# A reordered prologue, and partitions renumbered so that h is loaded by one DMA, in a two-layer pairwise-product kernel

**Trace summary.** How to read it: one execution, slowest core, us unless ns; L and a number is a source line. 1 busy time by engine, 2 the same in 40 slices (tenths; PEclk the granted TensorE clock), 3 DMA queues, 4 the chain that set the end, 5 groups by cost and what they waited for, 6 DMA issues and landing times.

```text
span 1386.8 us, 18961 instructions
## 1 busy us (share of the span) xinstructions
PE 1356.8 (98%) x6276; PEld 484.4 (35%) x6276; DVE 1180.0 (85%) x389; ACT 546.8 (39%) x1427; POOL 1189.4 (86%) x420
## 2 busy tenths in 40 slices
PE   5799999999999999999999999999999999999998
PEld 1233333333333333333333333333333333333332
DVE  7588988888988889888889888888888888888875
ACT  2334344434344344344344444343443443443432
POOL 6588989888888889898889898988888888888983
PEclk9899999999999999999999999999999999999999
DMA  9656655655656666566566556566566555565520
GB/s 349 166 165 188 195 168 171 181 168 177 200 158 181 173 171 192 182 172 181 155 191 191 172 171 185 160 178 200 165 173 180 179 177 186 169 185 161 162 72 1
DMA packets 59269, 240.95 MB, mean 174 GB/s; under 512 B 9718, under 2 KB 9974, under 8 KB 55030
## 3 DMA queue, kind: packets, MB, share of 16 engines
q1 hardware_dynamic: 51446, 228.69, 55.8%
q10 hardware_dynamic: 7808, 12.07, 3.0%
HBM read 228.66 MB, written 12.06 MB: 174 GB/s over the span
## 4 chain that ended last, share of the span: by engine, by line
PE 96%; DMA 2%; DVE 1%; SPq 0%; ACT 0%; ACTq 0%; issue 0%
PE acc L477 96%; DMA hrep<-h_scratch 1%; DMA z<-w1t 1%; DVE z L384 0%; DVE w1s L399 0%; SPq L213 0%; ACT h L324 0%; DMA h_scratch<-h 0%; ACTq L312 0%; SPq L224 0%; PE acc L530 0%; ACTq L314 0%; DVE pooled L417 0%; ACT h L304 0%; ACT h L359 0%
## 5 line engine op out<-in xcount | busy, mean ns | idle before, releaser
L477 PE MATMUL acc<-z,w2s 128*64 128x512 f32 x4096 | 889.1, 594 | 10.4 <-DVE z L384 7.8
L384 DVE TENSOR_TENSOR z<-hrep,operand 128x3072 f32<-128x3072 f32 (+1 forms) x256 | 779.7, 3085 | 135.8 <-DMA hrep<-h_scratch 77.2
L428 POOL TENSOR_TENSOR z<-hrep,xs 128x1024 f32<-128x1024 f32 (+1 forms) x256 | 742.1, 2927 | 107.0 <-PE acc L477 61.8
L288 ACT COPY operand<-xs 128x1024 f32<-128x1024 f32 x384 | 386.2, 1014 | 656.7 <-DVE z L384 375.9
L477 PEld LDWEIGHTS acc<-z,w2s 128*64 128x64 f32 x4096 | 315.9, 137 | 578.2 <-issue 565.4
L477 PE MATMUL acc<-z,w1s 128*64 128x512 f32 x2048 | 450.0, 597 | 15.6 <-DVE z L396 8.0
L428 POOL TENSOR_TENSOR z<-xs 128x1024 f32<-128x1024 f32 (+1 forms) x128 | 372.7, 2933 | 73.9 <-PE acc L477 62.6
L384 DVE TENSOR_TENSOR z<-xs,operand 128x2048 f32<-128x2048 f32 (+1 forms) x127 | 391.4, 3085 | 47.0 <-ACT operand L288 36.9
L477 PEld LDWEIGHTS acc<-z,w1s 128*64 128x64 f32 x2048 | 158.4, 138 | 300.9 <-issue 291.8
L294 ACT ACTIVATE h<-h 128x64 f32<-128x64 f32 x256 | 61.7, 243 | 77.6 <-issue 77.6
L324 ACT ACTIVATE h<-acc,bias_s 128x64 f32<-128x64 f32 x248 | 73.9, 322 | 12.8 <-PE acc L477 12.8
(11 more groups left out here) (8 smaller groups left out, 3.5 us busy)
## 6 DMA issues: line engine op xcount, KB each, us to landing
xs<-xp SPq DMA_DIRECT2D x256, 512.0 KB, 3.3
hrep<-h_scratch SPq DMA_DIRECT2D x32, 1680.0 KB
diag<-x SPq DMA_DIRECT2D x64, 256.0 KB, 3.8
diag<-x SPq DMA_DIRECT2D x64, 128.0 KB, 3.6
h_scratch<-h ACTq DMA_DIRECT2D x64, 128.0 KB
hrep<-h_scratch SPq DMA_DIRECT2D x32, 240.0 KB
hrep<-h_scratch SPq DMA_DIRECT2D x32, 128.0 KB
h_scratch<-h ACTq DMA_DIRECT2D x64, 56.0 KB
```

What stands on the lines that cost most here:

```text
L288: act.copy(operand[at(s, i)[1]][:, :], xs[:, x_parity, slot, :]).then_inc(operand_ready, 1)
L384: dve.tensor_tensor(z[:, place, 0:many, :], vectors(s, i, parity, 0, many), operand[buffer][:, :].unsqueeze(1).broadcast_to((P, many, W)), ...
L428: pool.tensor_tensor(z[:, place, lo:BLK, :], vectors(s, i, parity, lo, BLK), xs[:, x_parity, slot, :].unsqueeze(1).broadcast_to((P, BLK - ...
L477: mm = pe.matmul(acc[h * FEAT:(h + 1) * FEAT, :], weights[0:count], values[:, h * T:(h + 1) * T], start=first, stop=last)
```

**Starting point.**

| | before |
|---|---|
| time, median of 3 runs | 1387.57 us (1387.03 to 1389.08) |
| profiled execution's own time | 1388.64 us |
| its span in the profile | 1386.8 us |
| mean granted TensorE clock | 0.993 of full speed |
| PE busy | 1356.8 us (98%) |
| DVE busy | 1180.0 us (85%) |
| POOL busy | 1189.4 us (86%) |
| ACT busy | 546.8 us (39%) |
| DMA, mean over the span | 174 GB/s |

**Reference program.**

```python
r_x = jax.random.normal(..., (512, 64, 64))       # batch, features, embedding
x0 = x[:, :, None, :]
h = x
for W, b in ((W1, b1), (W2, b2)):                 # W: (64, 64 * 64)
    z = (x0 * h[:, None, :, :]).reshape(b_, f0 * f0, d)
    h = jax.nn.relu(jnp.einsum('oc,bcd->bod', W, z) + b[None, :, None])
    xs.append(h)
pooled = jnp.sum(jnp.concatenate(xs, axis=1), axis=2)
return pooled @ Wfc.T + bfc
```

**Modification.** The partitions are numbered so that block c of h serves the eight partitions 8c to 8c+7; the features need no reordering. h is kept in DRAM once, as 16 blocks of 4 rows, is stored by two DMAs and loaded by one DMA of 128 partitions that reads each block eight times.

In the prologue, W1 and its transpose come in four parts between the slots of x; ACT copies the later parts of the transpose to PSUM, and DVE adds part by part. The transpose's landing place is `hrep` instead of a ring buffer of z. The first sixteen chunks are made one or two at a time, split anew between DVE and POOL, and used in the order in which they come. Layer 1 of step 0 accumulates in `acc2`, so layer 1 of step 1 in `acc1` needs no wait for it. The relu of step 0 comes one operand copy sooner, its pooling later. The small weights move to ACT's queue, slot 4 of x of step 1 comes ahead of slots 0 to 3, and w2 is loaded in two parts, the second behind the first load of h.

In the diff, blank lines are dropped, and the host's part (`lay_out`) is cut.

```diff
--- before.py
+++ after.py
@@ -43,20 +43,12 @@
 BLK = 4
 NBLK = FEAT // BLK
 MATCH = NBLK - 1
-MAIN = MATCH * (NBLK // 2 - 1)
-SPARE = MATCH * (NBLK // 2)
-NSPARE = P - SPARE
 SLOTS = 2 * BLK
 DIAG = FEAT + FEAT // 2
 C1 = BLK * BLK
 C2 = SLOTS * BLK
-KS = NBLK // 2 - 1
-ORDER = [MATCH] + 2 * list(range(MATCH))
-HROWS = (1 + MATCH + KS) * BLK
+SHARE = P // NBLK
@@ -65,31 +57,35 @@
 RING = 4
 OPERANDS = 3
 V_CHUNKS = (3, 2, 3, 3)
+FIRST_V = (4, 2, 2, 3)
+W2_FIRST = 2 * BLK
+W1_PARTS = [(0, 4), (4, 8), (8, 12), (12, 17)]
 DMA = 16
+def partition(c, k):
+    return SHARE * c + k
 def partition_features():
     feats = np.zeros((P, SLOTS), np.int64)
     hblk = np.zeros(P, np.int64)
     four = np.arange(BLK)
-    for n in range(MATCH):
-        for k in range(1, KS + 1):
-            p = n * KS + k - 1
-            feats[p] = np.concatenate([(n + 2 * k) % MATCH * BLK + four, n * BLK + four])
-            hblk[p] = (n + k) % MATCH
-        feats[MAIN + n] = np.concatenate([MATCH * BLK + four, n * BLK + four])
-        hblk[MAIN + n] = n
-    for s in range(NSPARE):
-        one, two = ORDER[s] * BLK, ORDER[s + NSPARE] * BLK
-        feats[SPARE + s] = [one, one + 1, two, two + 1, one + 2, one + 3, two + 2, two + 3]
-        hblk[SPARE + s] = MATCH
+    for c in range(MATCH):
+        for k in range(SHARE):
+            one, two = ((c + k) % MATCH, (c - k) % MATCH) if k else (MATCH, c)
+            feats[partition(c, k)] = np.concatenate([one * BLK + four, two * BLK + four])
+            hblk[partition(c, k)] = c
+    for k in range(SHARE):
+        one, two = 2 * k * BLK, (2 * k + 1) * BLK
+        feats[partition(MATCH, k)] = [one, one + 1, two, two + 1, one + 2, one + 3, two + 2, two + 3]
+        hblk[partition(MATCH, k)] = MATCH
     return feats, hblk
-def feature_order():
-    return np.array([ORDER[r // BLK] * BLK + r % BLK for r in range(FEAT)])
 def build(nc, x, xp, w1, w1t, w2, bias, wfc, bfc, out):
@@ -117,7 +113,7 @@
         out_s = sb("out_s", [HALVES, PAIRS * TILE_B])
-        w1t_s = z[:, RING - 1].rearrange("p c t -> p (c t)")[:, 0:(C1 + 1) * FEAT].rearrange(
+        w1t_s = hrep[:, 1].rearrange("p c t -> p (c t)")[:, 0:(C1 + 1) * FEAT].rearrange(
             "p (c o) -> p c o", o=FEAT)
         operand = [ctx.enter_context(nc.psum_tensor(f"operand{b}", [P, W], F32))
@@ -125,13 +121,19 @@
         acc1 = ctx.enter_context(nc.psum_tensor("acc1", [P, T], F32))
         acc2 = ctx.enter_context(nc.psum_tensor("acc2", [P, T], F32))
-        h_dram = nc.dram_tensor("h_scratch", [2, HROWS, W], F32, kind="Internal").ap()
+        w1t_p = acc1[:, :].rearrange("p (c o) -> p c o", o=FEAT)
+        h_dram = nc.dram_tensor("h_scratch", [2, NBLK, BLK * W], F32, kind="Internal").ap()
+        h_rows = h_dram.rearrange("i c (b t) -> i (c b) t", b=BLK)
         weights_loaded = sem("weights_loaded")
-        w1_loaded = sem("w1_loaded")
+        w1_loaded = [sem(f"w1_loaded{i}") for i in range(BLK)]
+        w1t_copied = sem("w1t_copied")
         w1_summed = sem("w1_summed")
         w2_loaded = sem("w2_loaded")
-        w1_rest_loaded = sem("w1_rest_loaded")
+        w2_rest_loaded = sem("w2_rest_loaded")
         x_first = [sem(f"x_first{a}") for a in range(BLK)]
         xa_loaded = [sem(f"xa_loaded{i}") for i in range(2)]
@@ -155,7 +157,7 @@
         out_ready = sem("out_ready")
         out_stored = sem("out_stored")
-        SLOT_DMAS, DIAG_DMAS, STORE_DMAS, H_DMAS, W_DMAS = 1, 4, 4, 3, 3
+        SLOT_DMAS, DIAG_DMAS, STORE_DMAS, H_DMAS, W_DMAS = 1, 4, 2, 1, 3
         def fixed(s):
             return isinstance(s, int)
@@ -193,11 +195,6 @@
         block = ctx.enter_context(nc.Block())
-        def rows(tensor, index, row, dims, run_rows=1):
-            whole = tensor[index]
-            return bass.AP(tensor=whole.tensor, offset=whole.offset + row * W,
-                           ap=[[step * W, n] for step, n in dims] + [[1, run_rows * W]])
         @block.sync
         def _(sp):
             def value(v):
@@ -218,12 +215,10 @@
                     sp.wait_ge(zv_ready, made)
                     sp.wait_ge(zg_ready, made)
-                for lo, hi, row, dims in ((0, MAIN, 2 * BLK, [[BLK, MATCH], [BLK, KS]]),
-                                          (MAIN, SPARE, BLK, [[BLK, MATCH]]),
-                                          (SPARE, P, 0, [[0, NSPARE]])):
-                    sp.dma_start(hrep[lo:hi, parity, :, :].rearrange("p b t -> p (b t)"),
-                                 rows(h_dram, parity, row, dims, BLK)
-                                 ).then_inc(h_loaded[parity], DMA)
+                sp.dma_start(hrep[:, parity, :, :].rearrange("p b t -> p (b t)"),
+                             h_dram[parity].unsqueeze(1).broadcast_to((NBLK, SHARE, BLK * W))
+                             ).then_inc(h_loaded[parity], DMA)
             def load_diag(g):
                 xg = x[g]
@@ -231,28 +226,36 @@
                     sp.dma_start(dst[0:FEAT], xg[0:FEAT, :]).then_inc(diag_loaded, DMA)
                     sp.dma_start(dst[FEAT:DIAG], xg[odd:FEAT:2, :]).then_inc(diag_loaded, DMA)
+            def load_w1(part):
+                lo, hi = W1_PARTS[part]
+                sp.dma_start(w1s[:, lo:hi, :], w1[:, lo:hi, :]).then_inc(w1_loaded[part], DMA)
+                sp.dma_start(w1t_s[:, lo:hi, :], w1t[:, lo:hi, :]).then_inc(w1_loaded[part], DMA)
             load_slot(0, 0, BLK)
             load_slot(0, 0, 0)
-            sp.dma_start(w1s[:, 0:BLK, :], w1[:, 0:BLK, :]).then_inc(w1_loaded, DMA)
-            sp.dma_start(w1t_s[:, 0:BLK, :], w1t[:, 0:BLK, :]).then_inc(w1_loaded, DMA)
-            for slot in range(1, BLK):
-                load_slot(0, 0, slot)
+            load_w1(0)
+            load_slot(0, 0, 1)
             load_slot(0, 0, BLK + 1)
-            sp.dma_start(w1s[:, BLK:, :], w1[:, BLK:, :]).then_inc(w1_rest_loaded, DMA)
-            sp.dma_start(w1t_s[:, BLK:, :], w1t[:, BLK:, :]).then_inc(w1_rest_loaded, DMA)
-            for slot in range(BLK + 2, SLOTS):
-                load_slot(0, 0, slot)
+            load_w1(1)
+            load_slot(0, 0, 2)
+            load_slot(0, 0, 3)
+            load_slot(0, 0, BLK + 2)
+            load_w1(2)
+            load_slot(0, 0, BLK + 3)
+            load_w1(3)
             load_diag(0)
-            sp.dma_start(bias_s[:, :], bias).then_inc(weights_loaded, DMA)
-            sp.dma_start(wfc_s[:, :, :], wfc).then_inc(weights_loaded, DMA)
-            sp.dma_start(bfc_s[:, :], bfc).then_inc(weights_loaded, DMA)
-            for slot in range(SLOTS):
+            load_slot(1, 1, BLK)
+            for slot in range(BLK):
                 load_slot(1, 1, slot)
-            sp.dma_start(w2s[:, :, :], w2).then_inc(w2_loaded, DMA)
+            for slot in range(BLK + 1, SLOTS):
+                load_slot(1, 1, slot)
+            sp.dma_start(w2s[:, 0:W2_FIRST, :], w2[:, 0:W2_FIRST, :]).then_inc(w2_loaded, DMA)
             sp.wait_ge(zd_ready, 1)
             load_diag(1)
             load_h(0, 0, STORE_DMAS * DMA, None)
+            sp.dma_start(w2s[:, W2_FIRST:, :], w2[:, W2_FIRST:, :]).then_inc(w2_rest_loaded, DMA)
             def step(s, parity, half):
                 if is_last(s):
                     return
@@ -295,13 +298,16 @@
                                           accum_out=pooled[:, layer, g, b:b + 1])
                 last.then_inc(done, 1)
-            def layer1_end(g, parity, half):
+            def layer1_relu(g, parity, half):
                 act.wait_ge(zd_used, g + 1)
                 if not (fixed(g) and g == 0):
                     act.wait_ge(h1_stored, g * (STORE_DMAS * DMA))
                     act.wait_ge(h1_pooled, g)
-                act.activation(h1[:, :], acc1[:, :], ACT.Relu, bias=bias_s[:, 0:1]
+                else:
+                    act.wait_ge(weights_loaded, W_DMAS * DMA)
+                acc = acc2 if fixed(g) and g == 0 else acc1
+                act.activation(h1[:, :], acc[:, :], ACT.Relu, bias=bias_s[:, 0:1]
                                ).then_inc(h1_ready, 1)
                 act.wait_ge(h1_ready, g + 1)
@@ -309,12 +315,8 @@
                     act.wait_ge(h_loaded[parity], half * (H_DMAS * DMA))
                 for h in range(HALVES):
                     cols = slice(h * T, (h + 1) * T)
-                    act.dma_start(h_dram[parity, 0:FEAT, cols], h1[h * FEAT:(h + 1) * FEAT, :]
+                    act.dma_start(h_rows[parity, :, cols], h1[h * FEAT:(h + 1) * FEAT, :]
                                   ).then_inc(h1_stored, DMA)
-                    act.dma_start(h_dram[parity, FEAT:HROWS, cols],
-                                  h1[h * FEAT + BLK:h * FEAT + BLK + KS * BLK, :]
-                                  ).then_inc(h1_stored, DMA)
-                pool_rows(0, g, h1, h1_pooled)
             def layer2_end(g, s):
@@ -326,10 +328,19 @@
                                           accum_out=pooled[:, 1, g, b:b + 1])
                 last.then_inc(h2_ready, 1)
```

(149 more changed lines are left out.)

**Predicted.** The prediction took TensorE to bound the steady loop, so only the head could shorten: 5.8 + 1 + 4.9 = 11.7 us gained, tail unchanged, giving 1375.9 us, 8 times in 10 between 1371.5 and 1381.5 us.

**Outcome.** Run time stayed within half a per cent, down by 0.46%.

| | before | after |
|---|---|---|
| time, median of 5 runs | 1387.76 us (1387.03 to 1389.08) | 1381.7 us (1379.76 to 1382.47) |
| ratio, 95% interval | | 0.9954 (0.9942 to 0.9966) |
| profiled execution's own time | 1388.64 us | 1382.47 us |
| span | 1386.8 us | 1380.7 us |
| PE busy | 1356.8 us | 1356.1 us |

The change is faster by 6.1 us (0.5%), where 11.7 us were forecast. The traced execution of after is the slowest of its five.

A forecast was written before the change was run, and what follows sets the result against it.

The forecast's parts named there:

- The loop belongs to TensorE: Steady loop: TensorE alone from 57.72 us, 1292.14 us in one piece; an unchanged number of matmuls cannot shorten it.
- The rival: Each of 32 steps: eightfold reading slows the load, 1 us stall each, 1,413 us; slower by over 0.2%: 0.04.
- The relu of step 0 is held by slot 5 of x and not by layer 1: Head: relu behind slot 5's copy, at 28.6 us; store issued at 29.3 instead of 35.08 us, 5.8 us gained.
- The stores: Head, stores of h: two instead of four save about 1.5 us, counted as 1 us in the sum.
- this risk: Head, stores of h: loads still in the queues may take back the about 1.5 us saved.
- The load of h: Head, first load of h: 128 partitions spread evenly over the engines, 7.5 us for 12.38, 4.9 us gained.
- Layer 1 of step 1 ends near 41 us and holds nothing: Head: layer 1 of step 1 ends near 41 us, before layer 2 starts near 46 us, so does not hold it.
- The sum: Head: relu 5.8, stores 1 and load 4.9 make 11.7 us; layer 2 starts near 46 us instead of 57.72.

**Why the direction was right and the size half.**

**The cause of the outcome.** The kernel became 6.1 us faster (1387.76 to 1381.7 us) because its head became shorter: layer 2 of step 0, from which TensorE runs without a break, starts at 51.12 us instead of 57.72. Of these 6.6 us, 5.06 come from the earlier relu of step 0 and 1.99 from a load of h with one issue instead of three, while 0.45 are lost on stores that wait among the loads. The reordered prologue alone started 4.25 us sooner and took 1384.5 us against 1387.93; the renumbering with its one load alone started 3.29 us sooner and took 1385.57.

**The loop belongs to TensorE: right.** Its unbroken piece took 1292.14 us before and 1292.55 after, though DVE's waiting for h fell from 77.2 to 24.5 us in all. The rival, that a load which reads each block eight times would stall TensorE in every step, did not come about.

**The relu of step 0 is held by slot 5 of x and not by layer 1: right.** Layer 1 of step 0 ended at 27.10 us (25 forecast), 7.2 us before the 34.33 of the kernel before; the copy of slot 5 began at 28.36 us, on the landing of the slot; the store was issued at 30.02 us (29.3 forecast). Forecast gain 5.8 us, measured 5.06.

**The stores: wrong by 1.5 us.** I credited two stores instead of four with 1 us. They took 5.55 us from issue to landing against 5.10. The two issues took 1.15 us, so the first part did shrink; but at 30 us the queues still held x, diagonal and weight loads (408 GB/s between 27 and 30 us), which the later stores of before had not met (73 GB/s between 34.5 and 40.2 us, nearly all of it the stores). In the kernel with the renumbering alone, whose relu came as late as before, the same two stores landed 3.89 us after their first issue (34.92 to 38.81). So two stores instead of four do save 1.21 us (5.10 to 3.89), and storing sooner costs 1.66 us (3.89 to 5.55). The forecast had named this risk and priced it at 0.5 us.

**The load of h: the step that failed.** I put the 12.38 us down to the uneven split into 105, 15 and 8 partitions and gave one even load of 128 partitions 7.5 us. It took 12.02 us, and 12.10 with the renumbering alone, so the even split shortened the transfer by 0.36 and 0.28 us. The other 1.63 us of the 1.99 gained are the two issues that fell away (40.18 to 41.81 us before), which the forecast had not counted. What held the load goes with the form of the source's pattern: loaded from 128 rows of x in their natural order, the same 2 MB took 7.55 us and the kernel 1375.32 us, in a layer 2 that then works on rows of x instead of h. Every load of 16 KB rows whose source is written as sixteen groups of eight took 11.9 to 12.9 us, with different rows or repeated ones, of x or of h, 16, 20, 128 or 256 KB apart. Its packets took 1.23 to 1.25 us each in the median, against 0.61 us. The fast load is also the only one in which each row lies right behind the last, but that is not the reason as far as the traces tell: a plain run of 128 rows with gaps between them, the second part of w2, moved 26 bytes in a nanosecond per packet, the fast load 27, the slow one 13. No run took rows in unbroken order in the form of sixteen groups.

**Layer 1 of step 1 ends near 41 us and holds nothing: wrong by 5.7 us, without effect here.** In the changed kernel it ended at 46.67 us. TensorE had waited 3.40 us for its first product, which DVE could not begin before 27.08 us for want of x, began at 30.50 us and was granted 0.50 until 33 us. Because h came later still, TensorE waited another 4.45 us. With the fast load, layer 1 of step 1 ended at 45.57 us and layer 2 began at 46.95 us, so a load of 7.5 us brings the start to about 47 us; much below that, layer 1 of step 1 would hold it.

**What the slow load cost.** Two kernels load the same 128 rows of x in place of h and differ only in the order and form of that load, one run each: in natural order 1375.32 us, in sixteen groups of eight 1380.99 us. Of these 5.7 us, 3.95 are the start of layer 2 (46.95 and 50.90 us), and 1.69 the length of TensorE's unbroken piece (1289.57 and 1291.26 us). The second part is clock: behind its start the fast kernel was granted 1.00 (2.4 GHz), the slow one 0.89 on average from 51 to 66 us. In the traced execution of the changed kernel itself, the slowest of five, the clock cost more: it was granted 0.50 (1.2 GHz) from 51 to 57 us, with 8 matmuls in each 3 us against 14 and 16, and its piece was 2.98 us longer than with the fast load. The wait before a stretch does not settle the clock alone: the changed kernel fell to 0.50 behind a wait of 3.40 us, and the kernel with the fast load stayed at 1.00 behind one of 3.68 us, both near 31 us. The forecast had no term for the clock. Between before and after it made little difference, as their unbroken pieces differ by 0.41 us.

**The sum.** Forecast 5.8 + 1 + 4.9 = 11.7 us, measured 5.06 - 0.45 + 1.99 = 6.6 us. The time of 1381.7 us lies 0.2 us above the upper end of the range (1381.5), and the load accounts for 2.9 of the missing 5.1 us, the stores for 1.45 and the relu for 0.7.

**What to carry to other kernels.**

A DMA to 128 partitions is not yet a fast one: write its source as a plain run of 128 rows where you can (whether h would gain by being stored so, repeated, no run tried), and compare the time of its packets with that of a plain load of the same piece size before you put its length down to bytes or balance. When a head is shortened, price what it will now meet: transfers moved earlier stand in queues that were empty before. A wait of TensorE costs its own length and can cost a stretch at half clock behind it, so read the granted clock of the stretch.

**What the runs showed of the hardware that I had not expected.**

- A load of 128 x 16 KB from DRAM took 7.55 us with a source of 128 consecutive rows and 11.93 us with the same number of different rows written as 16 groups of 8; each packet took 611 and 1226 ns in the median.
- Reading 256 KB eight times took 12.08 us, reading 2 MB of different rows in the same form 11.93 us, and spacing the blocks 20 or 128 KB apart changed nothing (12.21 and 12.85 us).
- SP's issue of the load took 333 ns in the plain form, and 574 ns (from h) to 586 ns (from x) in the other.
- After 4.45 us of waiting TensorE ran at half clock for six us, after 1.38 us it did not fall; but after 3.40 us it fell in one kernel, and after 3.68 us it did not in another.
